# Graph node update on Trainium2: one column of node rows fetched one row at a time by SyncE and ScalarE, two GpSimd gathers placed behind the last mend

### What is the reference?

```python
seg_sum = segment_sum(edge_attr, row, N)        # N = 3125, edge_attr [103125, 32]
seg_max = segment_max(edge_attr, row, N)
cnt = segment_sum(ones, row, N)
seg_mean = seg_sum / maximum(cnt, 1.0)
seg_max = where(cnt > 0, seg_max, 0.0)
h = concatenate([seg_sum, seg_max, seg_mean, u[batch]], axis=1)   # [N, 97]
h = relu(h @ W1 + b1) @ W2 + b2                                   # [N, 64]
out = layernorm(x + h)
```

### What does the change do?

Column 24, the last of the third part, is no longer fetched by POOL. Its 125 rows are fetched one by one: rows 0 to 63 by SP, behind all its other fetches, and rows 64 to 124 by ACT, 32 ahead of the last pipeline, then 10, 10 and 9 inside its rounds k = 2, 3 and 4. The addresses go through DRAM into registers, as for the nine columns of the first part. Columns 23 and 24 of the second part, which POOL gathered ahead of the last mend's gather, are gathered behind it.

```diff
+LAST_J = NODE_J - 1
+SP_LAST = 64
+ACT_LAST = [(64, 96), (96, 106), (106, 116), (116, NODE_P)]
...
 POOL_PLAN = [...
-             ("fetch", 1, 0, NODE_J), ("mend", 2), ("fetch", 2, 0, NODE_J)]
+             ("fetch", 1, 0, NODE_J - 2), ("mend", 2), ("fetch", 1, NODE_J - 2, NODE_J), ("fetch", 2, 0, LAST_J)]
 SP_PLAN = [...
-           ('rows', 8, 0), ('rows', 8, 1), ('rows', 8, 2), ('rows', 8, 3), ('nodes', 30, 36)]
+           ('rows', 8, 0), ('rows', 8, 1), ('rows', 8, 2), ('rows', 8, 3), ('nodes', 30, 33), ('last_at',), ('nodes', 33, 36), ('last_get',),
+           ('last',)]
...
# SP
+            def last_places():
+                sp.wait_ge(last_b_ready, 1)
+                sp.dma_start(last_at_d[0, 0:NODE_P].rearrange("(p n) -> p n", n=1), last_b[0:NODE_P, :]).then_inc(last_at_out, 16)
+            def last_load():
+                sp.wait_ge(last_at_out, 16)
+                sp.dma_start(node_at[0:1, 1, 0:NODE_P], last_at_d[0:1, 0:NODE_P]).then_inc(last_at_in, 16)
+            def last_rows():
+                sp.wait_ge(last_at_in, 16)
+                sp.wait_ge(mend_out, 16 * NP_)
...
+                for r0 in range(0, SP_LAST, ROW_N):
+                    _, at = nc.values_load_multi_w_load_instructions(
+                        node_at[0:1, 1, r0:r0 + ROW_N], engines=[mybir.EngineType.SP], ...)
+                    for r in range(ROW_N):
+                        p = r0 + r
+                        sp.dma_start(got[p:p + 1, NP_ - 2, LAST_J, :].bitcast(U8), flat[:, bass.ds(at[r], 4 * FR)]).then_inc(last_by_sp, 16)
...
# ACT
             nc.scalar.activation(warm[:, :], eps_s[:, :], ACT.Sqrt)
+            def last_rows(p0, p1):
...
+                _, at = nc.values_load_multi_w_load_instructions(
+                    node_at[0:1, 1, p0:p1], engines=[mybir.EngineType.Activation], ...)
+                for r in range(p1 - p0):
+                    p = p0 + r
+                    act.dma_start(got[p:p + 1, NP_ - 2, LAST_J, :].bitcast(U8), flat[:, bass.ds(at[r], 4 * FR)]).then_inc(last_by_act, 16)
+            act.wait_ge(last_at_in, 16)
+            act.wait_ge(mend_out, 16 * NP_)
+            last_rows(*ACT_LAST[0])
             for k in range(NB + 3):
+                if 1 <= k - 1 < len(ACT_LAST):
+                    last_rows(*ACT_LAST[k - 1])
...
# DVE
+                    if s == NP_ - 1:
+                        v.tensor_scalar(last_b[:, :], at_f[:, LAST_J:NODE_J], float(P * M[s]), 4.0 * FR, ALU.add, ALU.mult).then_inc(last_b_ready, 1)
...
-                    dve.wait_ge(fetch_last[k], 16 * (b - a))
+                    if k < NB - 1:
+                        dve.wait_ge(fetch_last[k], 16 * (b - a))
+                    else:
+                        dve.wait_ge(last_by_sp, 16 * SP_LAST)
+                        dve.wait_ge(last_by_act, 16 * (NODE_P - SP_LAST))
```

More of the change, by code:

```diff
@@ L156, in gnn_kernel @@
     act_at_d = nc.dram_tensor("act_at_d", [len(ACT_BATCHES), P], U32, kind="Internal").ap()
+    last_at_d = nc.dram_tensor("last_at_d", [1, P], U32, kind="Internal").ap()
     row_at_d = nc.dram_tensor("row_at_d", [len(ROW_BATCHES), P], U32, kind="Internal").ap()
@@ L228, in gnn_kernel @@
         node_b = sb("node_b", [P, NODE_S], U32)
+        last_b = sb("last_b", [P, 1], U32)
         row_b = sb("row_b", [P, ROW_RING], U32)
@@ L362, in gnn_kernel @@
         act_out = [sem(f"act_out{i}") for i in range(len(ACT_BATCHES))]
+        last_b_ready = sem("last_b_ready")
+        last_at_out = sem("last_at_out")
+        last_at_in = sem("last_at_in")
+        last_by_sp = sem("last_by_sp")
+        last_by_act = sem("last_by_act")
         node_ready = sem("node_ready")
@@ L505, in node_places @@
                     sp.dma_start(node_at_d[j, 0:NODE_P].rearrange("(p n) -> p n", n=1), node_b[0:NODE_P, j:j + 1]).then_inc(node_at_out, 16)
+            def last_places():
[7 more added lines that the diff above has]
+                sp.wait_ge(mend_out, 16 * NP_)
+                flat = scanned_d[NP_ - 1].bitcast(U8).rearrange("(a n) f -> a (n f)", a=1)
+                for r0 in range(0, SP_LAST, ROW_N):
+                    _, at = nc.values_load_multi_w_load_instructions(
+                        node_at[0:1, 1, r0:r0 + ROW_N], engines=[mybir.EngineType.SP], min_val=0, max_val=(P * M[NP_ - 1] + P) * 4 * FR,
+                        skip_runtime_bounds_check_because="a node's end is a row of the scanned part or of the block after it")
+                    for r in range(ROW_N):
+                        p = r0 + r
+                        sp.dma_start(got[p:p + 1, NP_ - 2, LAST_J, :].bitcast(U8), flat[:, bass.ds(at[r], 4 * FR)]).then_inc(last_by_sp, 16)
             def first_nodes():
@@ L553, in _ @@
                     first_nodes()
+                elif step[0] == "last_at":
+                    last_places()
+                elif step[0] == "last_get":
+                    last_load()
+                elif step[0] == "last":
+                    last_rows()
                 elif step[0] == "nodes":
@@ L804, in _ @@
             nc.scalar.activation(warm[:, :], eps_s[:, :], ACT.Sqrt)
+            def last_rows(p0, p1):
+                flat = scanned_d[NP_ - 1].bitcast(U8).rearrange("(a n) f -> a (n f)", a=1)
+                _, at = nc.values_load_multi_w_load_instructions(
+                    node_at[0:1, 1, p0:p1], engines=[mybir.EngineType.Activation], min_val=0, max_val=(P * M[NP_ - 1] + P) * 4 * FR,
+                    skip_runtime_bounds_check_because="a node's end is a row of the scanned part or of the block after it")
+                for r in range(p1 - p0):
[4 more added lines that the diff above has]
+            last_rows(*ACT_LAST[0])
             for k in range(NB + 3):
+                if 1 <= k - 1 < len(ACT_LAST):
+                    last_rows(*ACT_LAST[k - 1])
                 if 0 <= k - 1 < NB:
```

### What does the profiler show before the change?

How to read it: one execution, slowest core, us unless ns; L and a number is a source line. 1 busy time by engine, 2 the same in 40 slices (tenths; PEclk the granted TensorE clock), 3 DMA queues, 4 the chain that set the end, 5 groups by cost and what they waited for, 6 DMA issues and landing times.

```text
span 1139.3 us, 24301 instructions
## 1 busy us (share of the span) xinstructions
PE 553.9 (49%) x5871; PEld 478.5 (42%) x5874; DVE 660.0 (58%) x1956; ACT 343.2 (30%) x1774; POOL 845.9 (74%) x880
## 2 busy tenths in 40 slices
PE   5878675737634444453467445744313321610047
PEld 4767574626624443343457144643312220500014
DVE  7878666686523433343366553533369999652924
ACT  5434353424423232323305033521302220400013
POOL 4777777777777777777777777777777777777763
PEclk7887755555555555555555555555555555555576
DMA  3001103023121010110111101010147763103521
GB/s 119 15 15 38 39 14 102 14 68 112 37 15 38 15 38 16 38 37 15 38 15 39 31 21 38 14 38 15 38 162 258 227 193 124 57 13 127 189 72 44
DMA packets 45563, 72.26 MB, mean 63 GB/s; under 512 B 25945, under 2 KB 39730, under 8 KB 43780
## 3 DMA queue, kind: packets, MB, share of 16 engines
q10 hardware_dynamic: 5456, 39.95, 9.6%
q0 software_dynamic: 27584, 15.30, 6.2%
q1 hardware_dynamic: 12404, 15.76, 5.5%
HBM read 30.34 MB, written 40.60 MB: 62 GB/s over the span
## 4 chain that ended last, share of the span: by engine, by line
POOL 54%; issue 19%; DVE 10%; PE 8%; DMA 4%; ACTq 2%; ACT 1%; another core or an unknown queue 1%; POOLq 0%; DVEq 0%
POOL sorted L581 51%; DVE rs L1319 2%; DVE rs L1321 2%; POOL got L623 2%; DMA sorted<-rows,place 2%; PE misc_p L847 2%; ACTq L739 2%; DMA xs<-sorted 1%; DVE hot_c L1046 1%; PE entry_p L891 1%; PE entry_p L892 1%; PE match L881 1%; DVE const_p L1079 1%; PE match L882 1%
## 5 line engine op out<-in xcount | busy, mean ns | idle before, releaser
L581 POOL DMA_INDIRECT sorted<-rows,place x793 | 771.9, 973 | 251.6 <-issue 238.7
L665 ACT ACTIVATE rank_of<-match 128x128 bf16<-128x128 f32 x806 | 210.2, 292 | 440.9 <-PE match L882 186.4
L881 PE MATMUL match<-hot_t 128*128 128x128 bf16 x806 | 172.8, 303 | 168.5 <-ACT hot_t L654 167.3
L891 PE MATMUL entry_p<-part,hot_t 94*128 94x34 bf16 x806 | 115.7, 244 | 217.3 <-DVE part L1085 215.4
L891 PEld LDWEIGHTS entry_p<-part,hot_t 94*128 94x128 bf16 x806 | 98.8, 126 | 229.2 <-DVE part L1085 226.7
L881 PEld LDWEIGHTS match<-hot_t 128*128 128x128 bf16 x806 | 112.3, 142 | 191.9 <-issue 180.8
L665 ACT ACTIVATION_READ_ACCUMULATOR rank_of<-match 128x1 f32 x806 | 180.1, 223 | 0.0
L882 PE MATMUL match<-before,ident_b 128*128 128x128 bf16 x806 | 175.1, 306 | 0.0
L654 ACT COPY hot_t<-hot_tp 128x1024 bf16<-128x1024 bf16 (+1 forms) x101 | 102.5, 1015 | 216.3 <-PE hot_tp L866 199.5
L1099 DVE TENSOR_TENSOR place<-base,rank 128x8 uint32<-128x8 f32 (+1 forms) x101 | 16.9, 167 | 223.3 <-POOLq L589 144.8
L892 PE MATMUL entry_p<-part,hot_t 94*128 94x34 bf16 x806 | 116.3, 245 | 0.0
(11 more groups left out here) (181 smaller groups left out, 816.1 us busy)
## 6 DMA issues: line engine op xcount, KB each, us to landing
sorted<-rows SPq DMA_DIRECT2D x1152, 0.1 KB
feat<-scanned SPq DMA_DIRECT2D x1125, 0.2 KB
scanned<-rs ACTq DMA_DIRECT2D x4, 4096.0 KB, 19.4
rows<-in_edge_attr SPq DMA_DIRECT2D x20, 640.0 KB
sorted<-rows,place POOLq DMA_INDIRECT x793
sorted<-rows ACTq DMA_DIRECT2D x512, 0.1 KB
xs<-sorted ACTq DMA_DIRECT2D x4, 2048.0 KB, 12.6
scanned<-rs ACTq DMA_DIRECT2D x1, 4288.0 KB, 13.2
```

Source lines behind the costliest of these rows:

```text
L581: pool.indirect_dma_start(out=sorted_d[s], out_offset=bass.IndirectOffsetOnAxis(ap=place[0:n, slot, t:t + 1], axis=0), in_=rows[0:n, at, t ...
L665: ins = nc.scalar.activation(rank_of[:, par, t, :], match[h][:, (t % (BT // 2)) * P:(t % (BT // 2) + 1) * P], ACT.Relu, accum_out=rank[:, ...
L881: nc.tensor.matmul(o, hot_t[:, par, t, :], hot_t[:, par, t, :], start=True, stop=False)
L891: nc.tensor.matmul(o, hot_t[0:HI, par, t, :], part1[0:HI, par, :, t], start=True, stop=False)
```

### How long did it take before?

| what | value |
|---|---|
| time, median of 3 | 1137.85 us (1136.85 to 1138.25) |
| the profiled execution's own time | 1141.09 us |
| its span | 1139.3 us |
| POOL busy | 845.9 us (74%) |
| DVE busy | 660.0 us (58%) |
| PE busy | 553.9 us (49%) |
| ACT busy | 343.2 us (30%) |
| chain that ended last, POOL's share | 54% |

### What was predicted before the run?

POOL was taken to set the pace where the change acts, the last pipeline itself from block 5 on. The mend's -1.7 us and ACT's +2 us summed to about 0: 1137.9 us, range 1135.3 to 1141.2 us.

### Did it help?

Change in run time: +0.96%.

| | before | after |
|---|---|---|
| time, median | 1137.35 us (4 runs, 1136.67 to 1138.25) | 1148.36 us (4 runs, 1147.51 to 1149.11) |
| profiled execution, own time | 1141.09 us | 1148.61 us |
| its span | 1139.3 us | 1146.8 us |

The ratio is 1.0096, with a 95% interval of 1.0079 to 1.0114: the kernel is slower by 11.0 us. The two profiled spans differ by 7.5 us only, as the execution of before that was profiled took 3.7 us more than the median of before; where that went is seen further down.

The account below looks back on a forecast made before the run.

Parts of the forecast that it names:

- The gain at the mend: Third part's mend's gather on POOL: starts at about 1087.3 instead of 1089.00, so everything behind it comes 1.7 us earlier.
- Column 24 off POOL brings nothing by itself: Last pipeline from block 5 on: the pipeline is the limit and doesn't wait for columns 21 to 24; no gain.
- The cost on ACT: ACT's row copies ahead of and inside the last pipeline: waits absorb part, block 5's copy some 2 us late, +2 us.
- The tail: End of the last pipeline: from block 5's rows landing at 1122.8 us, some 14 us more to the last store.
- strongest way to the other side: ACT's copies at 0.45 us or more beside SP's hold blocks 4 and 5 some 5 us: 1141.5 us; slower side 0.23.

### Why was the prediction wrong?

It said 1137.9 us, no change that counts. The kernel took 1148.36 us, 11.0 us more than before. The main cause is ACT's 29 row copies inside the rounds of the last pipeline: taken out of the kernel whose address store had been moved early, so that 29 rows of column 24 lack the third part, they brought it from 1143.42 us to 1133.79 us, 9.6 us less. The second cause is a store of 125 words, which came just ahead of the third scan's load.

**The gain at the mend: seen in the traces, not told from nothing in the time.** The prediction had the third part's mend's gather 1.7 us earlier, bound by the landing of the scan's last store. With this reordering alone the gather came 1.1 us earlier, counted from the start of the scan (0.7 to 1.5 us in the four profiled kernels in which the store of the addresses didn't hold the scan), and the kernel took 1134.96 us against 1135.56 us before (ratio 0.9993, 0.9981 to 1.0004). The two moved gathers did fit into POOL's wait, as it said.

**Column 24 off POOL brings nothing by itself: this stands as far as it was tested.** The prediction held that from block 5 on the pipeline, and not POOL, is the limit. With the early store, the reordering, SP's 64 copies and ACT's first 32, and no copies in the rounds, the kernel took 1133.79 us (ratio 0.9982, 0.9971 to 0.9994), 1.2 us below the reordering alone, and the intervals overlap.

**The cost on ACT: the step that failed.** The prediction summed all of ACT's copies up to 2 us: its waits were to take up the rest, so that block 5's copy would stand 2 us behind its new earliest time. The durations were good: the first 32 copies took 11.5 us of issue against 12.1 us taken, and the three insertions held ACT 4.20, 4.61 and 2.86 us, 11.7 us in all, against 11 us. But with the early store block 5's copy stood at 1129.88, 9.5 us behind the 1120.40 of the kernel with only the reordered gathers.

There was slack for the first hold only. With only the reordered gathers the pipeline took 21.7 us from block 0's copy to block 5's; with the 32 copies ahead of it and none in its rounds it took 16.3 us, as each block's rows were already there, or nearly so, when the pipeline came to it. These two executions give an estimate of 5.4 us for the slack, and the first hold, which put block 0's copy at 1104.01, 5.3 us late, used it by that estimate. The rest of ACT's waits was no slack: in them ACT waited for PE's result of the same block. From block 1's copy to block 5's, ACT was neither busy nor issuing for some 5.1 us without the rounds' copies (10.80 less 5.66 busy) and for some 3.2 us with them (20.40 less 5.53 busy and 11.67 of holds). So of 11.7 us some 2 us fell into waits and 9.6 us went into the time. Each insertion stood ahead of an activation for which PE was waiting: PE then stood idle for 2.48, 1.43 and 0.58 us. No kernel had the rounds' copies without the 32 ahead of the pipeline, so what they would cost alone is not shown.

The two windows from block 1's copy to block 5's, with the rounds' copies and without (columns: us, busy and count of PE, its loads, DVE, ACT, POOL, then the granted clock, DMA share, GB/s):

```profile
1109.50:1129.90 20.40, 15.91 (x66) 9.39 (x65) 5.68 (x23) 5.53 (x14) 9.09 (x10) 0.75 0.14 29
```

```profile
1109.50:1120.30 10.80, 10.80 (x66) 7.44 (x65) 5.00 (x20) 5.66 (x13) 8.05 (x10) 0.98 0.19 39
```

PE ran the same 66 matmul records in both, busy for 15.9 us at a mean clock of 0.75 in the one (0.5 is 1.2 GHz and 1.0 is 2.4 GHz) and for 10.8 us at 0.98, without a gap, in the other. So PE was busy 5.1 us longer with the rounds' copies, and idle for 4.5 us. Whether the copies lowered the clock is not shown, since the kernel with only the reordered gathers had a lower one still in the same stretch, with PE hardly idle:

```profile
1103.79:1120.40 16.61, 15.82 (x67) 9.82 (x65) 5.41 (x22) 5.90 (x14) 12.65 (x14) 0.69 0.18 35
```

How the 9.6 us part between ACT's holds and the slower PE was not tried apart. The Trainium skill, page "TensorE: Matmul & The Clock Gate", section "What's actually happening", states that the throttled clock is the default and activity releases it. These windows agree in part: 0.98 where PE never paused and 0.75 where it did, but 0.69 where it was busy for 15.8 of 16.6 us.

**The store of the addresses: missing from the prediction.** The prediction named the row copies and never priced the one DMA that carries their addresses to DRAM, 500 bytes in 125 writes of 4 bytes side by side. SP issued it at 1035.24, when the last scatter, the second part's mend's gather and the third scan's load were to go. That gather landed after 6.0 us in place of 2.6 us, and the scan began 6.0 us later than before. With the store 39 us earlier the kernel took 1143.42 us; at its place in a form 128 words wide it took 1148.60 us on the same chip. With the store added to the reordering alone, and no row copies, the kernel took 1138.10 us, and the same with the store's words 512 bytes apart 1135.19 us. So it is worth 3 to 5 us, and it costs by where its words lie, not by their size alone. That writes into one stretch of DRAM queue behind one another, and others behind them, fits these runs, but no trace shows the memory itself, so why the words side by side hold others stays open. The Trainium skill, page "DMA: Bandwidth & Descriptors", section "Specifications", states that transfers below 512 B are done as read-modify-write. No run here shows that. It alone isn't the hold: the words 512 bytes apart are as small and held nothing (a landing of 2.5 us against 7.2 us).

**The tail: a number of one execution.** The prediction took some 14 us from the landing of block 5's rows to the end. The profiled execution before ran that tail with PE at 1.2 GHz, as the window from its block 5 on shows:

```profile
1124.40:1139.30 14.90, 10.24 (x35) 7.26 (x35) 6.58 (x33) 5.97 (x23) 1.04 (x1) 0.50 0.19 50
```

and of after, from its block 5 on:

```profile
1135.40:1146.80 11.40, 6.17 (x37) 4.08 (x35) 5.97 (x29) 5.85 (x23) 0.00 (x0) 0.93 0.19 54
```

With the clock at 0.93 the changed kernel needed 11.4 us, and the kernel with only the reordered gathers 11.3 us. This is no gain of the change: that execution before took 1141.09 us where the median is 1137.35 us. It hides 3.5 us of the loss if the two profiles alone are compared.

**The sum.** By the medians of the runs on one chip, and for the store by the difference of two ratios, in us: reordering -0.6, the copies outside the rounds and the column off POOL -1.2, the copies in the rounds +9.6, the store +3.4 (1.0096 less 1.0066, of 1135.6 us), together +11.2 against 11.0 measured. The first three are differences along one chain of kernels, so that they add up to the loss with the early store is no test of its own. The prediction's strongest way to the other side was that copies at 0.45 us each would hold the blocks back, to 1141.5 us (its own terms, -1.7 and +5, give 1141.2), and at 0.33 us each nearly the whole gain was to stay. The copies in the rounds ran at 0.34 us each (0.40 us with the loading of their addresses), and they held the blocks back all the same, so it was not their pace that the prediction had wrong.

### What carries over to other kernels?

An engine's waits in a pipeline are slack only once: if a first hold makes the pipeline late, it already runs at its own pace, and the next hold is paid nearly in full (here 9.6 of 11.7 us), so place new work either ahead of the pipeline, as far as its slack reaches, or on an engine that no block waits for. Price the small helper DMAs of a change too, by what goes to the same memory right behind them. Before a stage's length is taken from one profiled execution, set that execution's own time beside the median.

### What did the runs show of the hardware?

- A store of 125 words of 4 bytes that lie side by side in DRAM raised the landing of a gather that POOL started within 1.1 us of it from 2.5 or 2.6 us to 6.0 us (the changed kernel) and 7.2 us (the store without any row copies), with 128 words to 9.1 us; with the words 512 bytes apart it was 2.5 us.
- SP and ACT, each copying rows one by one at the same time, kept their pace: 32 copies in 11.0 to 11.5 us on ACT, 64 in 23.2 to 23.4 us on SP, 0.34 to 0.37 us each. Ahead of them ACT needed another 1.9 us: with the early store its warming activation ended at 1091.1, POOL went on behind the landed mend at 1090.97, and the first copy came at 1093.0.
